# Graph attention on one core: the adjacency multiplied in directly, the low halves of the moving operand moved from VectorE to GpSimd

**Trace summary.** How to read it: one execution, slowest core, us unless ns; L and a number is a source line. 1 busy time by engine, 2 the same in 40 slices (tenths; PEclk the granted TensorE clock), 3 DMA queues, 4 the chain that set the end, 5 groups by cost and what they waited for, 6 DMA issues and landing times.

```text
span 219.3 us, 6188 instructions
## 1 busy us (share of the span) xinstructions
PE 204.2 (93%) x2215; PEld 178.4 (81%) x2215; DVE 199.6 (91%) x301; ACT 169.5 (77%) x275; POOL 24.4 (11%) x44
## 2 busy tenths in 40 slices
PE   6599969999999899999999999999999999999990
PEld 6488759888886789999877899998868999989680
DVE  2939899999999989999999699999996999999974
ACT  2349999999998199999881699998834999985042
POOL 1447011000000000004100000013000000050023
PEclk9859999999999999999999999999999999999997
DMA  6999999999999999999999999999999998011002
GB/s 161 372 418 422 415 419 421 422 418 417 421 416 418 415 412 391 385 345 392 383 419 418 368 332 395 343 360 401 406 412 420 291 413 321 0 51 45 0 1 100
DMA packets 20497, 73.25 MB, mean 334 GB/s; under 512 B 2420, under 2 KB 2688, under 8 KB 20352
## 3 DMA queue, kind: packets, MB, share of 16 engines
q1 hardware_dynamic: 19440, 69.74, 81.7%
q0 software_dynamic: 608, 3.16, 3.5%
q10 hardware_dynamic: 432, 0.13, 0.2%
HBM read 70.91 MB, written 2.11 MB: 333 GB/s over the span
## 4 chain that ended last, share of the span: by engine, by line
ACT 40%; PE 28%; issue 15%; DVE 11%; DMA 2%; POOL 1%; ACTq 0%; SPq 0%; DVEq 0%
ACT mask L561 25%; PE ps L430 15%; PE ps L433 9%; DVE w L819 7%; ACT gs L546 5%; ACT en L634 3%; ACT acc L636 3%; DMA xs<-in_x 2%; PE ps L398 2%; PE ps L432 2%; ACT hs L536 1%; ACT w L529 1%; PE ps L369 1%; POOL w L323 1%; DVE res L904 1%
## 5 line engine op out<-in xcount | busy, mean ns | idle before, releaser
L430 PE MATMUL ps<-gs,w 128*128 128x258 f16 x1024 | 176.5, 273 | 4.2 <-DVE gs L826 2.6
L433 PE MATMUL ps<-gs,w 128*128 128x129 f16 x1024 | 173.8, 220 | 0.0
L819 DVE SCALAR_TENSOR_TENSOR w<-cp,cqp,mask 128x1024 f32<-128x1024 bf16 (+1 forms) x124 | 158.0, 1327 | 1.0 <-ACT mask L561 0.6
L561 ACT ACTIVATE mask<-ring 128x1024 bf16<-128x1024 int32 x124 | 124.2, 1049 | 4.3 <-DVE w L819 2.4
L430 PEld LDWEIGHTS ps<-gs,w 128*128 128x128 f16 x1024 | 99.9, 98 | 21.0 <-DVE gs L826 6.2
L433 PEld LDWEIGHTS ps<-gs,w 128*128 128x128 f16 x1024 | 99.9, 98 | 2.1
L336 POOL TENSOR_TENSOR res<-en,xs 128x1024 f32<-128x1024 f32 x3 | 7.1, 2364 | 149.5 <-DVEq L879 149.5
L621 ACT COPY acc<-ps 128x516 f32<-128x516 f32 x6 | 3.5, 590 | 19.2 <-PE ps L433 19.2
L546 ACT ACTIVATE gs<-hs,vf 128x129 f16<-128x129 f32 x32 | 12.3, 392 | 0.0
L398 PE MATMUL ps<-ww,w 128*128 128x130 f32 x64 | 10.5, 317 | 1.0 <-ACT w L529 0.9
L323 POOL TENSOR_SCALAR w<-xs,rstd,shift 128x128 f32<-128x128 f32 x22 | 10.1, 472 | 10.3 <-DVE shift L716 9.1
(11 more groups left out here) (78 smaller groups left out, 76.4 us busy)
## 6 DMA issues: line engine op xcount, KB each, us to landing
ring<-in_adjT SPq DMA_DIRECT2D x128, 512.0 KB, 10.3
xs<-in_x SPq DMA_DIRECT2D x3, 512.0 KB, 6.4
cp<-c_scratch POOLq DMA_DIRECT2D x1, 1536.0 KB, 10.3
out<-res POOLq DMA_DIRECT2D x3, 512.0 KB, 7.6
xs<-in_x SPq DMA_DIRECT2D x2, 256.0 KB, 3.6
out<-res SPq DMA_DIRECT2D x2, 256.0 KB, 2.0
wT_sb<-in_wT ACTq DMA_DIRECT2D x1, 64.0 KB, 4.3
ww<-in_W ACTq DMA_DIRECT2D x1, 64.0 KB, 5.6
```

Source lines behind the costliest of these rows:

```text
L430: nc.tensor.matmul(ps[:, i, 0:2 * D], hi, gs[:, jb, :], start=(jb == 0), stop=False)
L433: last = nc.tensor.matmul(ps[:, i, 0:D], lo, gs[:, jb, 0:D], start=False, stop=(jb == T - 1))
L561: nc.scalar.activation(mask[:, jb % MR, :], ring[:, jb % R, :], ACT.Relu, scale=LIFT).then_inc(mask_ready, 1)
L819: nc.vector.scalar_tensor_tensor(w[:, jb % WR, :], cp[:, bass.ds(s * SC, SC)], cqp[:, jb, 1:2], mask[:, jb % MR, :], ALU.max, ALU.min).the ...
```

**Timings so far.**

| what | value |
| --- | --- |
| time, median of 3 runs | 220.44 us (219.81 to 221.11) |
| the profiled execution's own time | 221.06 us |
| its span in the trace | 219.3 us |
| busy: TensorE, VectorE, ScalarE, GpSimd | 204.2, 199.6, 169.5, 24.4 us |
| first weights of stage 1 start, last low half of stage 1 starts | 23.95, 72.28 us |
| VectorE busy between those two | 48.20 of 48.33 us |
| stage 2, first weights to those of stage 3 (72.55 to 117.04 us) | VectorE busy 43.50 of 44.76 us (stretch 72.28 to 117.04) |
| TensorE, an undisturbed stretch (33 to 36 us) | 39 matmuls in 3 us, at granted clock 1.00 |
| GpSimd add of 128x256 at the end | 4 of them, 808 ns mean |

**Reference program.**

```python
def reference(x, adj, L0_gnn_W, L0_gnn_a):      # x 4096x128 fp32, adj 4096x4096 int32 (0 or 1)
    def _L0_gnn_ref(x, adj, W, a):
        ALPHA = 0.2
        NEG_INF = -9000000000000000.0
        h = x @ W
        F_out = h.shape[1]
        a1 = a[:F_out, 0]
        a2 = a[F_out:, 0]
        s1 = h @ a1
        s2 = h @ a2
        e = jax.nn.leaky_relu(s1[:, None] + s2[None, :], negative_slope=ALPHA)
        scores = jnp.where(adj > 0, e, NEG_INF)
        attention = jax.nn.softmax(scores, axis=1)
        h_prime = attention @ h
        return jax.nn.elu(h_prime)
    h = jnp.maximum(_layernorm(x, axis=-1), 0.0)
    x = x + _L0_gnn_ref(h, adj, L0_gnn_W, L0_gnn_a)
    return x
```

**Patch.** ScalarE makes no masks any more. VectorE reads the adjacency's integers out of the ring and multiplies by them. ScalarE instead squares the integers less a half, two blocks at a time, and sums them; the sums tell at the end whether all were 0 or 1 (otherwise the general path runs). A ring slot is free when both the weights and this sum are done. The low halves of `gs` go from VectorE (one instruction per block) to GpSimd, in units of two blocks: two multiplications into an fp32 buffer and one subtraction. The operand of the column sum gets 128 rows in place of 64. In the prologue all copies of h are on ScalarE, the running minimum is taken over three groups in place of four, and more idle matmuls are put in; the first products run on four banks over four blocks, and the first stage's quartered end has two blocks in place of four. Comments that begin with # were added here to tell the engines apart; the two parts of a function are shown without blank lines.

```diff
-    LIFT = 2.0 ** 96
+    LOW_AT = 4
     LAST = 4
-    WARM = 24
-    EARLY = 4
+    LAST0 = 2
+    WARM = 30
+    WARM_TURN = (6, 14, 10)
+    AHEAD = 8
...
-        mean_rows = sb("mean_rows", [64, D], fp16)
-        tiny = sb("tiny", [64, P], bf16)
+        mean_rows = sb("mean_rows", [P, D], fp16)
+        tiny = sb("tiny", [P, P], bf16)
...
-        mask = sb("mask", [P, MR, SC], bf16)
+        junk = sb("junk", [P, 2, 2, SC], bf16)
+        bits = sb("bits", [P, S * T // 2])
+        gf = sb("gf", [P, 2, 2, D])
+        zero = sb("zero", [P, 1])
...
-        RUN_GROUPS = G // 2
+        RUN_GROUPS = 3
+        EARLY_BANKS, LATE_BANKS = (0, 1, 6, 7), ((2, 3), (4, 5))
...
         # SyncE: the adjacency's ring
-            with sp.Fori(1, S * T // R) as r:
-                for k in range(R):
-                    sp.wait_ge(mask_ready, r * R + (k - R + 1))
-                    sp.dma_start(ring[:, k, :], adjT[r * R + k]).then_inc(adj_in[k], 16)
+            for n in range(S * T):
+                if n >= R:
+                    sp.wait_ge(w_ready, n - R + 1)
+                    sp.wait_ge(bits_ready, (n - R) // 2 + 1)
+                sp.dma_start(ring[:, n % R, :], adjT[n]).then_inc(adj_in[n % R], 16)
...
         # GpSimd
+            def g_low(u):
+                pool.wait_ge(v_ready, 1 if 2 * u < RUN_GROUPS * GT else 2)
+                if u >= 2:
+                    pool.wait_ge(g_lo, u - 1)
+                for k in range(2):
+                    last = nc.gpsimd.tensor_scalar(gf[:, u % 2, k, :], hs[:, 2 * u + k, H0:HW], vf[:, 2 * u + k:2 * u + k + 1],
+                                                   zero[:, :], ALU.mult, ALU.add)
+                last.then_inc(g_full, 1)
+                pool.wait_ge(g_full, u + 1)
+                pool.wait_ge(g_hi, 2 * u + 2)
+                nc.gpsimd.tensor_tensor(gs[:, 2 * u:2 * u + 2, D:2 * D], gf[:, u % 2, :, :], gs[:, 2 * u:2 * u + 2, 0:D],
+                                        ALU.subtract).then_inc(g_lo, 1)
+            pool.wait_ge(consts_ready, 1)
+            for u in range(5):
+                g_low(u)
             pool.wait_ge(rows_ready, 1)
             pool.dma_start(scratch[:, :], c_rows).then_inc(rows_out, 16)
+            for u in range(5, 8):
+                g_low(u)
             pool.wait_ge(rows_out, 16)
             pool.dma_start(cp[:, SC:N], scratch[:, :].rearrange("t q -> (t q)").partition_broadcast(P)).then_inc(c_in, 16)
+            for u in range(8, T // 2):
+                g_low(u)
...
         # TensorE
-                        pe.wait_ge(g_lo, jb + 1)
+                        pe.wait_ge(g_lo, jb // 2 + 1)
...
-                    for jb in range(T - LAST, T):
-                        products(s, first, jb, range(quarter * QB, (quarter + 1) * QB))
+                    for jb in range(T - (LAST0 if first else LAST), T):
+                        products(s, first, jb, range(quarter * QB, (quarter + 1) * QB), quarter == 3)
...
-            for jb in range(GB):
-                products(0, True, jb, range(0, HB))
+            pe.wait_ge(yT_ready, G)
+            for jb in range(GB0):
+                products(0, True, jb, EARLY_BANKS)
...
         # ScalarE
-            def sanitise(s, jb, first):
-                act.wait_ge(adj_in[jb % R], 16 * (s * (T // R) + (jb // R + 1)))
-                if not (first and jb < MR):
-                    act.wait_ge(w_ready, s * T + (jb - MR + 1))
...
-                    nc.scalar.activation(mask[:, jb % MR, :], ring[:, jb % R, :], ACT.Relu,
-                                         scale=LIFT).then_inc(mask_ready, 1)
+            def test_bits(s, pair, first):
+                for k in (2 * pair, 2 * pair + 1):
+                    act.wait_ge(adj_in[k % R], 16 * (s * (T // R) + (k // R + 1)))
+                if not (first and pair < 2):
+                    act.wait_ge(bits_ready, s * (T // 2) + (pair - 1))
+                k = 2 * pair % R
+                nc.scalar.activation(junk[:, pair % 2, :, :], ring[:, k:k + 2, :], ACT.Square, bias=-0.5,
+                                     accum_out=bits[:, bass.ds(s * (T // 2) + pair, 1)]).then_inc(bits_ready, 1)
...
         # VectorE
-                if jb < T - 1:
-                    dve.wait_ge(mask_ready, s * T + (jb + 1))
+                dve.wait_ge(adj_in[jb % R], 16 * (s * (T // R) + (jb // R + 1)))
...
                     nc.vector.scalar_tensor_tensor(
                         w[:, jb % WR, :], cp[:, bass.ds(s * SC, SC)], cqp[:, jb, 1:2],
-                        mask[:, jb % MR, :], ALU.max, ALU.min).then_inc(w_ready, 1)
+                        ring[:, jb % R, :], ALU.max, ALU.mult).then_inc(w_ready, 1)
...
-            def g_low(t):
-                dve.wait_ge(g_hi, t + 1)
-                nc.vector.scalar_tensor_tensor(gs[:, t, D:2 * D], hs[:, t, H0:HW], vf[:, t:t + 1], gs[:, t, 0:D],
-                                               ALU.mult, ALU.subtract).then_inc(g_lo, 1)
...
             for jb in range(GB0, T):
                 weights(0, jb, True)
-                g_low(jb)
```

More of the change, by code:

```diff
@@ L48, in gat_kernel @@
     R = 16
-    MR = 8
     WR = 8
@@ L78, in gat_kernel @@
     SMAX = 3.75
+    BITS = 2 * SC * 0.25 + 0.5
     RUNNING = math.log(2.0)
@@ L114, in gat_kernel @@
         ext = sb("ext", [P, 3])
-        viol = sb("viol", [P, 6])
+        viol = sb("viol", [P, 7])
         flag = sb("flag", [P, 1], i32)
@@ L180, in gat_kernel @@
         h_act = sem("h_act")
-        h_dve = sem("h_dve")
         ysum_ready = sem("ysum_ready")
@@ L205, in gat_kernel @@
         g_hi = sem("g_hi")
+        g_full = sem("g_full")
         g_lo = sem("g_lo")
-        mask_ready = sem("mask_ready")
+        bits_ready = sem("bits_ready")
         w_ready = sem("w_ready")
-        mask_half = sem("mask_half")
         w_half = sem("w_half")
@@ L242, in gat_kernel @@
         DVE_TILES = [1, 1, 1, 1, 1, 1, 1, 3]
-        H_DVE = (6,)
-        H_ACT = tuple(g for g in range(G) if g not in H_DVE)
-        RUN_GROUPS = G // 2
+        RUN_GROUPS = 3
+        EARLY_BANKS, LATE_BANKS = (0, 1, 6, 7), ((2, 3), (4, 5))
         block = ctx.enter_context(nc.Block())
@@ L254, in h_tiles @@
         def h_tiles(g):
[L256 to L264, removed]
+            v = ps[:, 2 + 2 * (g % 2):4 + 2 * (g % 2), 0:2 * HC].rearrange("p b (k c) -> p b k c", k=2)
+            return hs[:, g * GT:(g + 1) * GT, 0:HC].rearrange("p (b k) c -> p b k c", k=2), v
         def chosen(eng):
@@ L277, in _ @@
                 at += CHUNK[c]
-            for k in range(R):
-                sp.dma_start(ring[:, k, :], adjT[k]).then_inc(adj_in[k], 16)
-            with sp.Fori(1, S * T // R) as r:
-                for k in range(R):
-                    sp.wait_ge(mask_ready, r * R + (k - R + 1))
-                    sp.dma_start(ring[:, k, :], adjT[r * R + k]).then_inc(adj_in[k], 16)
+            for n in range(S * T):
[3 more added lines that the diff above has]
+                sp.dma_start(ring[:, n % R, :], adjT[n]).then_inc(adj_in[n % R], 16)
             for half in range(2):
@@ L294, in _ @@
             with sp.If(general == 1):
-                sp.wait_ge(mask_ready, S * T)
+                sp.wait_ge(w_ready, S * T)
+                sp.wait_ge(bits_ready, S * T // 2)
                 sp.dma_start(row_adj, adj_v[0]).then_inc(gen_adj, 16)
@@ L308, in _ @@
                                     base=0, pattern=[[-1, P]], channel_multiplier=1).then_inc(ident_ready, 1)
+            nc.gpsimd.memset(zero[:, :], 0.0)
             nc.gpsimd.memset(mean_rows[:, F:D], N * MEAN / 2)
-            nc.gpsimd.memset(tiny[:, :], TINY / 32)
+            nc.gpsimd.memset(tiny[:, :], TINY / 64)
             nc.gpsimd.memset(hs[:, :, H1:HW], 1.0).then_inc(consts_ready, 1)
@@ L381, in _, with keep_warm @@
                 nc.tensor.transpose(ps[:, 7, 0:P], ident[:, :], ident[:, :])
+            def keep_warm(n):
+                for _ in range(n):
+                    nc.tensor.matmul(ps[:, 6, 0:P], tiny[:, :], tiny[:, :], start=True, stop=True)
             pe.wait_ge(w_in, 32)
@@ L385, in _ @@
             nc.tensor.matmul(ps[:, 7, 0:2], wT_sb[:, :], a_sb[:, :], start=True, stop=True).then_inc(wa_mm, 1)
+            pe.wait_ge(consts_ready, 1)
+            keep_warm(WARM_TURN[0])
             turn(0)
+            keep_warm(WARM_TURN[1])
             pe.wait_ge(ww_ready, 1)
@@ L395, in _ @@
                 if g >= 2:
-                    wait_h(pe, g - 1)
+                    pe.wait_ge(h_act, g - 1)
+                if g == LOW_AT + 2:
+                    pe.wait_ge(bias_ready, 1)
                 for k in range(GT):
-                    last = nc.tensor.matmul(ps[:, 2 + 2 * (g % 2) + k // 2, (k % 2) * 256:(k % 2) * 256 + HC],
+                    last = nc.tensor.matmul(ps[:, 2 + 2 * (g % 2) + k // 2, (k % 2) * HC:(k % 2 + 1) * HC],
                                             yT[:, g % 2, k * P:(k + 1) * P], ww[:, :], start=True, stop=True)
                 last.then_inc(h_mm, 1)
```

(124 more changed lines are left out.)

8 lines of the change are left out of this document (removed).

**Estimate beforehand.** The prediction took stage 1 as bound by VectorE (48.20 of 48.33 us busy) and stages 2 to 4 as mostly filled by it. 220.4 + 13.5 (stage 1) - 1 (prologue) = 233 us, range 221 to 241.

**Effect.** The edit cost 2.9% of the run time.

The changed kernel takes 226.52 us (median, 225.92 to 227.99), the kernel before 220.39 us: a ratio of 1.029, 95% interval 1.023 to 1.034. It is slower by about 6.1 us. The profiled executions took 225.92 and 221.06 us; their spans are 224.3 and 219.3 us, 5.0 us apart, and five sections of the trace make up this difference. The other 1.1 us lies within the scatter between executions. At the end of a stage ScalarE copies the accumulators in two halves, and in these two traces the second copy starts as soon as TensorE has finished the stage.

What follows compares the result with a forecast made beforehand.

Steps and rivals of the forecast that it cites:

- Stage 1 grows by 10 to 17 us because the two engines shut each other out: First stage: VectorE sheds 8.3 us of low halves but loses 18 to 25 us to GpSimd, going from 48.3 to 58-65 us.
- GpSimd's work as 28 us: Stage 1: 16 units of two blocks, each two multiplications of 0.47 us and an addition of about 0.8, 1.75 us a unit.
- 0.65 to 0.9 of it: Stage 1: share of GpSimd's 28 us counted as shutting out VectorE's weights, giving 18 to 25 us.
- Stages 2 to 4 keep their length: Stages 2 to 4: also filled mostly by VectorE, weights keep their size; unchanged, less a few tenths for waits on masks.
- The prologue gains 1 us: Prologue: four masks leave ScalarE and the bias comes earlier, perhaps 1 us gained.
- Reading integers in place of masks costs nothing: VectorE's weights: they keep their size, and integers should be read as fast as masks.
- The strongest counter-case: Stage 1: GpSimd's short instructions fit between weights; stage falls to TensorE's about 43 us, time to about 215; chance of faster 0.17.

**Why the direction was right and the time came out lower.**

**The main cause.** The changed kernel is slower by 6.1 us (226.52 against 220.39 us) because the low halves of the moving operand were moved to GpSimd, whose reading instructions were stretched beside VectorE's two-input weight instructions. GpSimd's 16 units took 60.3 us where 16 undisturbed ones are 25 us, so TensorE waited 12.3 us for them and stage 1 grew by 12.84 us. With the low halves alone put back on VectorE, and all else as changed, the kernel took 215.25 us, 2.4% less than the kernel before (220.84 us beside it): stage 1 fell from 66.1 to 53.5 us.

**Stage 1 grows by 10 to 17 us because the two engines shut each other out: right in size by luck, half right in its way.** The forecast took GpSimd's work as 28 us and added 0.65 to 0.9 of it to VectorE's time, which was to become 58 to 65 us. Measured, VectorE was busy for 43.5 us from the first weights to the end of the last (48.2 before): 12 weight instructions took 15.81 us, 1.32 us each in place of 1.20, and it even waited 8.8 us for TensorE. The engine that stood still was GpSimd: two multiplications took 4.89 us beside back-to-back weights and 0.88 us in VectorE's pause. TensorE was then fed at GpSimd's 3.77 us per two blocks, where VectorE had fed it at 2.92 (twice 1.46); 16 times the difference is 13.6 us. That this lies in the forecast range is chance, since it was worked out for the other engine. The failed step is to take both kinds of GpSimd instruction as holding the weights up. With eight similar units added to GpSimd in the kernel before, for which nobody waited, the time rose by 4.7 us (225.49 against 220.84), 0.6 us per unit where 1.1 to 1.6 had been assumed: subtractions with two tensors held VectorE for about half a microsecond each, multiplications for 0.04 us, though they themselves were stretched to 1.52 us.

**That GpSimd is late because it reads, and not because its chain is long, was shown with fills in its place.** In the changed kernel the units were replaced by fills of constants, which read nothing on the chip. With the same signals in the same order and 1.8 us of fills a unit, longer than an undisturbed unit's 1.54, TensorE no longer waited for GpSimd, the weights ran at 1.20 us each, and the kernel took 216.41 us. The Trainium skill, page "SBUF — State Buffer", section "SBUF: two separate sides", states that VectorE and GpSimd share a port pair which is locked for a whole instruction by whichever starts first, and that a two-input VectorE instruction is concerned only against a GpSimd one that reads. The fills and the stretched multiplications agree with it. The section also states that the other engine fully blocks, and that is not what multiplications did to VectorE here: 0.04 us a block, where a whole one is 0.44 us.

**Stages 2 to 4 keep their length: wrong, they lost 4.6 us together, and this is the largest term that was missed.** The forecast costed the weights there and passed over the column sum's operand. With its 64 rows the step from one 128x258 matmul to the next, with the column sum's matmul between them, was 0.43 us, with 128 rows 0.23 us, eight times a stage. With this operand alone in the kernel before, stages 2 and 3 fell from 45.5 to 43.8 us and the time to 217.91 us (ratio 0.987, 0.982 to 0.993). With it stages 2 to the end lost 4.7 us, so masks had no visible part in the gain. Stages 2 and 3 had not been bound by VectorE alone, then, however full its row of busy time was.

**The prologue gains 1 us: right in sign, 3.27 us measured,** as the first weights start at 20.68 in place of 23.95 us. The same prologue ended at 21.06 and 20.96 us in the runs with the low halves on VectorE and with the fills, and the old one at 22.61 us in the run with the operand alone, so part of the 3.27 us is scatter. Which of the prologue's changes gave the rest was not tested.

**Reading integers in place of masks costs nothing: right.** A weight instruction has a median of 1.28 us in both kernels.

**The sum.** -3.27 + 12.84 - 4.57 = +5.0 us of span, against the forecast +13.5 - 1 = +12.5: the time came out lower because of the 4.6 us of the column sum's operand and the longer gain of the prologue. The strongest counter-case, that GpSimd's short instructions fit between the weights and the time falls to 215 us, did not happen with instructions that read; fills, which ran beside the weights, gave 216.41 us.

**What to carry to other kernels.**

Before moving work from VectorE to GpSimd, look in the trace for a two-input VectorE instruction that overlaps a reading GpSimd one, and ask for both engines what the collision does: here GpSimd, with the shorter instructions, was the one that was held up, and TensorE waited for it, though VectorE was relieved. Price every small part of a change by the distance between starts, not by busy time: an odd-shaped matmul in a uniform stream cost 0.27 us, more than a regular pair of matmuls (0.167 us), and eight of them in each of stages 2 to 4 were worth 4.6 us, more than the prologue's reordering (3.27 us). When a bottleneck is taken away, look who is next: with fills in place of GpSimd's units TensorE finished stage 1 early, but ScalarE, behind with its sums, came to the copies 3.7 us later.

**What the hardware showed unexpectedly.**

- The contention is lopsided: a GpSimd multiplication with scalars took 2.4 us beside back-to-back weights (0.44 alone), and 1.52 us beside weights that alternate with a short instruction, where it cost VectorE 0.04 us a block; a two-tensor subtraction cost it 0.5 us.
- A matmul with a 64-row operand between 128-row ones added 0.27 us to the step (0.43 against 0.167), the same one with 128 rows 0.06 us.
- Waiting costs twice: after 3 us with 0.26 us of matmuls the granted clock was 0.72 over the next 6 us, and in the run with the operand alone, after TensorE had been busy for 1.97 of 4 us, it was 0.60 and 0.55 in the two halves of the 4 us that followed.
